# Four low-part buffers and three kept tiles, and another order of the last index searches

**Profile.** The page is one execution under the profiler, slowest core; times in us unless marked ns, Lnnn a source line. Parts: engine busy times, 40 slices in busy tenths (PEclk is TensorE's granted clock), DMA queues, the critical chain, the costliest instruction groups (busy, mean ns, idle before and its releaser), DMA issues.

```text
span 1683.0 us, 19258 instructions
## 1 busy us (share of the span) xinstructions
PE 1603.7 (95%) x6570; PEld 1181.5 (70%) x6570; DVE 1344.7 (80%) x1151; ACT 1130.8 (67%) x1311; POOL 297.4 (18%) x262
## 2 busy tenths in 40 slices
PE   3699898999999999999999999999998999999998
PEld 3377676778878777877778687777786666654454
DVE  6788889878888888888888888888789999991122
ACT  7878877777867878877767667766565556552232
POOL 4000000000000000000000000000016555667775
PEclk9799999999999999999999999999999999999999
DMA  5499896989889898989889796988400332129996
GB/s 192 176 356 362 303 382 220 356 320 353 325 328 367 294 373 299 378 329 376 329 317 374 279 378 249 372 314 319 190 1 26 107 106 82 38 98 366 344 322 236
DMA packets 76332, 460.00 MB, mean 273 GB/s; under 512 B 9376, under 2 KB 19040, under 8 KB 22112
## 3 DMA queue, kind: packets, MB, share of 16 engines
q1 hardware_dynamic: 72160, 450.62, 72.4%
q0 software_dynamic: 4096, 8.40, 1.5%
HBM read 454.75 MB, written 4.19 MB: 273 GB/s over the span
## 4 chain that ended last, share of the span: by engine, by line
PE 75%; DVE 12%; ACT 6%; DMA 4%; issue 3%; ACTq 0%; SPq 0%; DVEq 0%
PE ps L1514 50%; PE ps L1442 13%; DVE lo L979 5%; DMA raw<-adj_t 3%; PE ps L1413 3%; PE ps L1415 2%; PE ps L1414 2%; PE ps L1375 2%; ACT hi L731 2%; DVE sm L1207 2%; DVE sm L1202 2%; PE ps L1417 1%; ACT operand L649 1%; DVE sq_wide L935 1%; ACT operand L758 1%
## 5 line engine op out<-in xcount | busy, mean ns | idle before, releaser
L979 DVE TENSOR_TENSOR lo<-raw,hi 128x2048 fp32r<-128x2048 f32 x345 | 789.0, 2290 | 145.8 <-PE ps L1514 106.8
L1514 PE MATMUL ps<-hi,split_x 128*128 128x512 f32 x2896 | 720.5, 391 | 0.0
L1514 PEld LDWEIGHTS ps<-hi,split_x 128*128 128x128 f32 x2896 | 545.1, 188 | 118.6
L731 ACT CAST hi<-raw 128x2048 fp32r<-128x2048 f32 x230 | 437.8, 1913 | 160.1 <-DMA raw<-adj_t 143.2
L1514 PE MATMUL ps<-lo,split_x 128*128 128x512 f32 x1448 | 407.2, 403 | 23.0 <-DVE lo L979 21.7
L1514 PEld LDWEIGHTS ps<-lo,split_x 128*128 128x128 f32 x1448 | 259.3, 188 | 113.6 <-issue 49.6
L728 ACT ACTIVATE hi<-raw 128x2048 fp32r<-128x2048 f32 x123 | 235.6, 1917 | 68.1 <-DMA raw<-adj 34.6
L1322 POOL TENSOR_TENSOR res<-res,bias_last 128x2048 f32<-128x2048 f32 x2 | 9.2, 4614 | 1178.5 <-DVE neg_sq L1250 1178.5
L1442 PE MATMUL ps<-raw,operand 128*128 128x512 f32 x472 | 206.3, 592 | 0.0
L1442 PEld LDWEIGHTS ps<-raw,operand 128*128 128x128 f32 x472 | 89.1, 190 | 103.7 <-issue 102.4
L1358 POOL DMA_INDIRECT operand<-rows,sm x128 | 122.0, 953 | 41.2 <-issue 37.2
(11 more groups left out here) (215 smaller groups left out, 1420.1 us busy)
## 6 DMA issues: line engine op xcount, KB each, us to landing
raw<-adj_t SPq DMA_DIRECT2D x354, 1024.0 KB, 5.4
raw<-adj SPq DMA_DIRECT2D x64, 1024.0 KB, 5.1
kept<-adj_t SPq DMA_DIRECT2D x5, 1024.0 KB, 9.7
operand<-rows,sm POOLq DMA_INDIRECT x128, 4.8
rows<-operand SPq DMA_DIRECT2D x7, 256.0 KB, 5.7
out<-res SPq DMA_DIRECT2D x7, 256.0 KB, 8.0
rows<-operand SPq DMA_DIRECT2D x1, 192.0 KB, 2.1
out<-res SPq DMA_DIRECT2D x1, 192.0 KB, 2.1
```

The costliest lines, as they stand in the source:

```text
L731: nc.scalar.copy(hi[:, n % HI, :], tile).then_inc(hi_ready, 1)
L979: nc.vector.tensor_tensor(lo[:, n % LO, :], loaded(s, t), hi[:, n_hi % HI, :].bitcast(F32), ALU.subtract).then_inc(lo_ready, 1)
L1514: ins = nc.tensor.matmul(ps[:, 4 * half + b, :], w, tile[:, b * BANK:(b + 1) * BANK], start=(t == 0 and j == 0), stop=True, skip_group_che ...
```

**Timings so far.**

- median of 3 runs: 1683.69 us (1680.12 to 1685.29)
- profiled execution, own time: 1684.8 us
- its span: 1683.0 us
- TensorE busy: 1603.7 us, 95%
- VectorE busy: 1344.7 us, 80%
- ScalarE busy: 1130.8 us, 67%
- TensorE busy, 200 to 300 / 300 to 400 / 400 to 500 / 500 to 600 us: 94.1 / 98.9 / 100.0 / 99.5%
- low-part subtractions, 128x2048: 2290 ns each
- loads of 1 MB in the sweeps, issue to landing: 5.1 to 5.3 us
- loads of 1 MB from 1480 to 1530 us, issue to landing: 7.3 us
- last distance block leaves TensorE: 1494.05 us
- first 15 late tiles, all without a gap: 51.50 us
- first gather issued: 1509.3 us

**Reference program.**

```python
h = relu(layernorm(x));  x = x + L0(h, adj)   # hyperbolic layer: adj @ xt
h = relu(layernorm(x));  x = x + L1(h, adj)   # swish((adj @ x) @ W + b), twice
h = relu(layernorm(x));  x = x + L2(h, adj)   # row-normalised adj and adj.T products
h = relu(layernorm(x));  x = x + L3(h, adj)
# L3: z = leaky_relu(d * (adj @ (d * x)) @ W1 + b1)
#     S = exp(-dist(z_i, z_j) / 2), the 4 largest of each row kept
#     A2 = S + adj;  out = d2 * (A2 @ (d2 * x)) @ W2 + b2
```

**Change tried.** The low parts get four buffers, and the tiles (half 0, 14) and (half 1, 9) are no longer kept; the bytes are the same. One early tile goes one block earlier (after block 23 instead of 24). The row of squares stays in the first two low-part buffers. The index of block 29 is searched first among the last three, then those of blocks 30 and 31; the gathers wait for block 30 as before.

```diff
-RAW, HI, LO = 4, 4, 2
-KEPT = ((4, 9, 14), (4, 9))
+RAW, HI, LO = 4, 4, 4
+KEPT = ((4, 9), (4,))
...
-AFTER = dict(zip((9, 10, 11, 12, 13, 14, 15, 17, 18, 19, 21, 22, 24, 25, 26), EARLY_TILES))
+AFTER = dict(zip((9, 10, 11, 12, 13, 14, 15, 17, 18, 19, 21, 22, 23, 25, 26), EARLY_TILES))
...
-FOUND = [NK - 2, NK - 3, NK - 1]
+FOUND = [NK - 3, NK - 2, NK - 1]
...
-        sq_row = lo[:, :, :].rearrange("p a n -> p (a n)")
+        sq_row = lo[:, 0:2, :].rearrange("p a n -> p (a n)")
...
                 if k == 0:
-                    pool.wait_ge(ranked, index_at(FOUND[0]))
+                    pool.wait_ge(ranked, index_at(FOUND[1]))
```

**Forecast.** TensorE was taken to bound the twelve sweeps, with only its waiting left to win. From 1683.7 us, 12 won by deeper buffers and 2 lost at the end gave 1673.7, say 1674 us, range 1661 to 1686 us.

**After the run.** The edit cost 1.0% of the run time.

The change made the kernel slower: 1700.72 us median (1696.23 to 1710.56) against 1683.11 us before, ratio 1.0105 with a 95% interval of 1.008 to 1.013. The forecast was 1674 us. They are 11.4 us apart, while the medians are 17.6 us apart, so they show most of the loss and not all of it.

The account below looks back on a forecast made before the run.

Parts of the forecast that it names:

- Eight loads add 22.4 us of transfer; that still fits beside TensorE: In the sweeps: eight more tile loads, about 2.80 us each, raise the queue's share from 88.7% to about 91%, beside TensorE.
- 12 of the 21.7 us back by four low-part buffers: From 70 to 1205 us: low parts and loads up to two tiles earlier recover 12 of TensorE's 21.7 us wait.
- The end, forecast at 2 us lost: After the sweeps: TensorE loses 1.8 us waiting for block 29's buffers, gathers about 1 us in parallel; together 2 us.
- The way to the other side: In the sweeps: late extra loads cost TensorE 22.4 us, buffers win only 12; about 1696 us; slower by over 0.3%: 0.14.

**Why the prediction was wrong.**

The kernel took 1700.72 us, ratio 1.0105 (1.008 to 1.013), where 1674 us were forecast. **The main cause: two tiles that had buffers of their own now pass through the ring of four raw buffers, and take places in it.** It is the places that cost, not the transfers. With the eight added loads cut to an eighth of their bytes but left in the ring, the kernel was as slow as with the change (1.0085, interval 1.0057 to 1.0112). With all their bytes, but into buffers of their own, it was as fast as before (0.9994, interval 0.9977 to 1.0011).

**"Eight loads add 22.4 us of transfer; that still fits beside TensorE": the size was right and the conclusion failed.** The queue did go from 88.7 to 90.2% of the stretch, and the bytes did fit. But the step put the cost of the eight loads at nothing because it priced a load by bandwidth alone; the sweeps lost 13.0 us. A kept tile is also work for TensorE during which the ring refills, 2.8 us for a tile in high and low parts (twelve matmuls of about 0.233 us) and 3.43 us for a plain one. In the ring it gives no such cover and holds a buffer, and where it is a plain float32 tile, it holds it until TensorE is done with it. The load behind a plain tile 7 is then needed one tile earlier. In the tenth sweep tiles 7 and 9 are both plain. After the change the load behind tile 7 was issued at 947.95 us, when TensorE left that tile, and the DMA engines had been 22% busy in the 5 us before. ScalarE waited 6.13 us for it. VectorE waited 6.74 us for a square root that ScalarE takes behind that cast, and TensorE 4.28 us for the low part of tile 10, which VectorE makes after the step that needs that square root, 9 us after its high part was done. So in this sweep the order of work on ScalarE and VectorE carried the late load to a tile that was not late. The next eight matmuls with a high part took 3.15 us, at half the clock, where 1.98 us are usual. The sixth sweep went from 94.47 to 99.28 us and the tenth from 95.22 to 101.54, which is 11.1 of the 13.0 us that the twelve sweeps lost in the profiled execution. The medians are 17.6 us apart; no trace shows the rest. In the second sweep, where both kernels load tile 9 and only its buffer differs, TensorE's wait behind three plain tiles went from 2.59 to 4.69 us.

**"12 of the 21.7 us back by four low-part buffers": this step failed too.** With four low-part buffers and no added loads the kernel took 1688.48 us against 1683.99, ratio 1.0014 (0.9996 to 1.0032). There was no gain, and a small loss can't be excluded: in its profiled execution TensorE waited 30.1 us for low parts, not 21.7. That kernel reads two tiles from the buffers of others, so that no load is added. The 112.0 us in which VectorE waited for TensorE were slack. With them gone VectorE waited 149 us for ScalarE instead of 38.0, and ScalarE's wait for the loads of the transposed matrix stayed (143.2 us before, 141.6 with the four buffers). A low part can be early only if its raw tile is. The Trainium skill, "Perfetto Trace Analysis", section "Optimization Strategy", says to find the gaps of the engine that should be saturated and follow the semaphore that ends them, and that gaps which keep recurring can mean too few buffers for the next tile. The trace agrees on following the semaphore, with more steps. The one behind the 4.28 us is the low part's; behind it stand the square root, the cast of tile 11 and its load, and the missing buffer is the raw one that this load waited for. That gap stands once in its sweep, and does not recur in it.

**The end, forecast at 2 us lost, was right in kind, and 0.9 us were measured.** TensorE waited 1.25 us for the load behind block 29 (1.8 forecast), the gathers started 17.2 us after the last block instead of 15.4 us (about 1 forecast, 1.8 measured), and the stretch from the last block to the end took 0.9 us more. Searching block 29 first seems to have limited this: its index was done at 1516.26 us, while block 30's took until 1520.71 us. The old order was not run with three kept tiles, so that is not shown.

**The way to the other side was named with a time near the measured one, 1696 us, for a reason that fell.** It had the 22.4 us of transfer appear in TensorE's time and the deeper buffers win 12 back. The run that had those transfers without their places took the time of before, and the buffers won nothing, so the nearness of 1696 us is luck.

Not settled: with the three kept tiles but two low-part buffers the kernel lost 0.6%, with the four buffers but no added loads 0.14%, with both 1.05%; the rest (0.3%) is within the intervals, and may be a joint effect of the two. Not tried were a fifth raw buffer, and the square root of the tenth sweep moved ahead of the cast of tile 11, which would tell what the order of work adds to the loss. Also untested is why the distance phase took 2.5 us less; one early tile was moved there.

**What to carry to other kernels.**

A kept tile is worth more than the bytes it saves: it is work that needs no place in the load ring, and near tiles that hold their place for long, that work is what hides the refill. So price a tile moved into a ring by the places it takes and when each comes free, and not by the queue's share; a queue that is 90% busy on average was 22% busy just ahead of the stall here. Look also at what stands in order behind the wait on each engine: it can hold up a tile whose data have landed. When an engine waits for a buffer of its consumer, check first whether its supplier could feed it any earlier: if that one waits as well, deeper buffers may only move the wait, as they did here.

**What the runs showed of the hardware.**

- With more low-part buffers each load took longer from issue to landing, and the kernel was no faster: with four low-part buffers and the added loads the median was 6.8 us at a 90.2% share, with two low-part buffers and the same loads 5.1 us at 90.0%. The Trainium skill, "DMA: Bandwidth & Descriptors", section "Rules for kernel authors", says that issuing early and waiting late overlaps a transfer's fixed cost. Here the four buffers without added loads, which let loads be issued earlier, brought no gain (ratio 1.0014, 0.9996 to 1.0032).
- The queue took 8.3 MB more between 70 and 1205 us, at 89.6% instead of 88.7% of the engines' time, with no change of the kernel's time (0.9994).
- After TensorE had stood still for 4.28 us its granted clock was 0.50 from 959 to 962 us, and eight matmuls that otherwise took 1.98 us took 3.15 us. In the second sweep it was 0.50 from 192 to 197 us after a wait of 4.69 us, and before the change 1.00 from 191 to 195 us after one of 2.59 us.
